# New orders of work on five queues in a transformer chain: attention, LayerNorms, fillers, second attention, down projection

### What is the reference?

```
ln(x)   = (x - mean(x)) / sqrt(var(x) + 1e-5)
x = x + block(ln(x))            # attention a, then an MLP, each with its own LayerNorm (gains, biases) and residual
x = x + ffn(ln(x))
x = x + attn_b(ln(x))
x = x + ffn(ln(x))

block(x): h = ln1(x); q = h@wq + bq (16 heads of 16); k, v = h@wkv + bkv (one head, shared)
          p = softmax(causal(q k^T / 4)); y = (p v)@wo + bo + x
          return gelu(ln2(y)@wfc + bfc)@wproj + bproj + y          # wfc 256x1024
attn_b(x): qkv = x@w_qkv^T + b; softmax(q k^T / 16) v, one head of 256; @w_out^T + b
ffn(x):   (silu(x@gate8 * gs) * (x@up8 * us)) @ down8 * ds         # 256x768, weights rounded to fp8
```

### Which lines change?

It moves work between queues and changes orders; apart from the number of pieces of some copies the same values are computed. x's second half is loaded by ScalarE's queue and `wo` ahead of `rows`. The selection copies stand behind each `hn`. Both queries come before the key selection; v and the second query come earlier on ScalarE. Attention's steps have another order, with `wfc` cut in quarters by output columns (`quarter`) and two of them split later. LayerNorm 2 takes both stats first, `bvo` is made there, and the wide product runs the high parts of two chunks first. The projection of half 0 comes first as a whole; `z` takes the place of `mqk` behind it, with two warming matmuls; `up`'s second chunk is undone on ScalarE and the last chunk of down is lifted and dropped around LayerNorm 3. In attention b `mqk` and `wvo` follow the feed-forward, `values_out(0)` stands ahead of `g`, the constants between the halves of the scores. The down product waits behind all of gate and up, with the low part behind the high part of each tile.

```diff
-            for i in range(HALVES):
-                load(f"x{i}", x_in[:, i, :], x[0, tokens(i), :])
+            load("x0", x_in[:, 0, :], x[0, tokens(0), :])
...
         def _(act):
+            act.dma_start(x_in[:, 1, :], x[0, tokens(1), :]).then_inc(E("loaded_x1"), 16)
...
+            act.wait_ge(E("k"), 1)
+            act.activation(v_t[VT, :], banks[3][VT, 0:S], ACT.Identity, bias=col["bkv"][VT, :]).then_inc(E("v_t"), 1)
             query(0)
+            query(1)
             act.wait_ge(E("selk"), 1)
...
             stack(1, 1)
             stack(3, 5)
             round_fc(0)
+            maxima(0, 0, 2, 0)
+            exps(0)
+            maxima(1, 2, 2, 0)
+            exps(1)
+            maxima(2, 4, 4, 0)
+            exps(2)
             round_fc(1)
-            maxima(0, 0, 4, 0)
-            exps(0, 1)
-            round_fc(2)
-            exps(2)
-            maxima(2, 0, 2, 1)
-            exps(3, 4)
-            maxima(3, 2, 2, 1)
-            exps(5, 6, 7, 8, 9, 10, 11)
+            exps(3, 4, 5, 6, 7, 8, 9, 10, 11)
...
+            turned_weights(0, 1)
+            turned_weights(1, 2)
+            round_fc(2)
             round_fc(3)
+            act.wait_ge(E("bvo_made"), 1)
+            act.activation(bvo[:, :], banks[7][:, 0:H], ACT.Copy).then_inc(E("bvo"), 1)
+            act.activation(scratch[:, :], ident[:, 0:1], ACT.Gelu_apprx_tanh)
...
             undo("gate", 0)
+            act.activation(scratch[:, :], ident[:, 0:1], ACT.Silu)
             undo("gate", 1)
             undo("up", 0)
...
             split(3, 0, 0)
             keep(0)
+            undo("up", 1)
             split(3, 1, 7)
             keep(1)
```

```diff
 # GpSimd
             variance_power(2, 0)
             variance_power(2, 1)
-            for name in ("gate", "up", "down"):
-                for c in range(2):
-                    drop_grid(name, c)
+            wfc_low(2)
+            wfc_low(3)
+            for name, c in (("gate", 0), ("gate", 1), ("up", 0), ("up", 1), ("down", 0)):
+                drop_grid(name, c)
             variance_power(3, 0)
             variance_power(3, 1)
+            drop_grid("down", 1)
+            pool.wait_ge(E("bvo"), 1)
+            pool.tensor_tensor(bvo[:, :], bvo[:, :], row["bout"], ALU.add).then_inc(E("bvo_bout"), 1)
             variance_power(4, 0)
             variance_power(4, 1)
 # VectorE
+                selections(i, *(((0, 2), (0, 1)), ((1,), (2,)))[i])
...
             stats(2, 0, wo_out[0])
-            lifted("gate", 0)
-            norm(2, 0, wo_out[0])
             dve.wait_ge(E("wo"), 2)
             stats(2, 1, wo_out[1])
...
+            norm(2, 0, wo_out[0])
+            norm(2, 1, wo_out[1])
...
             stats(3, 0, proj_out[0])
+            lifted("down", 1)
             norm(3, 0, proj_out[0])
             dve.wait_ge(E("proj"), 2)
             stats(3, 1, proj_out[1])
+            lift_on("down", 1)
+            norm(3, 1, proj_out[1])
             split_low(3, 0)
-            norm(3, 1, proj_out[1])
             split_second(3, 7, 5)
-            undo("up", 1)
```

```diff
 # TensorE
             query(0)
+            query(1)
             ...
-            query(1)
...
             for c in range(3):
                 project(0, c)
-            project(1, 0)
             project(0, 3).then_inc(E("proj"), 1)
-            for c in range(1, 3):
+            for c in range(3):
                 project(1, c)
-            project(1, 3).then_inc(E("proj"), 1)
-            for t in range(KT):
-                ins = accumulate([(banks[6][:, H * t:H * t + H], wqk[:, k, tile(t)], wqk[:, KT + k, :]) for k in range(KT)])
-            ins.then_inc(E("mqk"), 1)
             pe.wait_ge(E("hn_0"), 3)
             turn(0, hn[:, 0, :]).then_inc(E("T_0"), 1)
+            project(1, 3).then_inc(E("proj"), 1)
+            for t in range(KT):
+                accumulate([(banks[6][:, t:t + 1], wqk[:, KT + k, tile(t)], b[:, k:k + 1]) for k in range(KT)])
...
             pe.wait_ge(E("hn_1"), 3)
             turn_apart(7, 5, hn[:, 1, :]).then_inc(E("T_1"), 1)
+            warm(4, 2)
...
+                def down(t):
+                    for part, ok in ((mid_hi, "fhi"), (mid_lo, "flo")):
+                        pe.wait_ge(E(ok), SPLIT_BEFORE[n] + t + 1)
+                        for i in range(HALVES):
+                            pe.matmul(banks[DOWN[i]][:, 0:H], part[:, t, tokens(i)], w8["down"][:, t, :],
+                                      start=(t == 0 and ok == "fhi"), stop=False)
...
             gated(3, GU)
             for t in range(KT):
-                accumulate([(banks[1][:, t:t + 1], wqk[:, KT + k, tile(t)], b[:, k:k + 1]) for k in range(KT)])
...
+                ins = accumulate([(banks[0][:, H * t:H * t + H], wqk[:, k, tile(t)], wqk[:, KT + k, :]) for k in range(KT)])
+            ins.then_inc(E("mqk"), 1)
...
             turn(4, hn[:, 0, :]).then_inc(E("T_0"), 1)
+            warm(3, 1)
+            pe.wait_ge(E("hn_1"), 4)
+            turn_apart(2, 1, hn[:, 1, :]).then_inc(E("T_1"), 1)
...
+            values_out(0)
...
+            pe.wait_ge(E("g_act"), 1)
+            for i in range(HALVES):
+                scores_b(i, 0)
+            query_constant(0)
+            pe.wait_ge(E("g_dve"), 1)
+            for i in range(HALVES):
+                scores_b(i, 1).then_inc(E("sb"), 1)
             query_constant(1)
+            values_out(1)
```

More of the change, by code:

```diff
@@ L523, in _ @@
             stack(0, 0)
+            stack(2, 2)
             def head_pairs(i):
@@ L546, in _ @@
             maxima(0)
-            stack(2, 2)
             maxima(1)
@@ L604, in _ @@
             turned_heads(0, 3)
+            lifted("gate", 0)
+            dve.wait_ge(E("ta"), 3)
+            normalise(3, 1, 6, HEADS // 2, HEADS)
             turned_heads(1, 5)
@@ L646, in _ @@
+            dve.wait_ge(E("hi2_act"), 3)
+            affine2(1, 0, banks[2][:, tile(0)], in_full, "full2_dve")
+            dve.wait_ge(E("hi2_dve"), 1)
+            dve.wait_ge(E("full2_dve"), 2)
+            low2(1)
+            dve.wait_ge(E("full2_act"), 2)
             low2(0)
-            low2(1)
             lift_on("gate", 0)
-            lifted("gate", 1)
-            lift_on("gate", 1)
-            for name in ("up", "down"):
-                for c in range(2):
-                    lifted(name, c)
-                    lift_on(name, c)
+            for name, c in (("gate", 1), ("up", 0), ("up", 1), ("down", 0)):
+                lifted(name, c)
+                lift_on(name, c)
@@ L888, in _ @@
             turn_maxima(1, 0, 2)
+            scores(7)
             scores(8)
-            pe.wait_ge(E("max"), 7)
-            scores(9)
-            pe.wait_ge(E("v"), 1)
-            for t in range(2):
-                pe.wait_ge(E("cleared"), t + 1)
-                values(t, 7)
-            pe.wait_ge(E("m_act"), 2)
-            pe.wait_ge(E("exp"), 3)
+            pe.wait_ge(E("m_dve"), 1)
+            pe.wait_ge(E("exp"), 2)
             shifted(4)
-            shifted(5)
             pe.wait_ge(E("max"), 8)
             turn_maxima(1, 2, 2)
+            scores(9)
             scores(10)
-            pe.wait_ge(E("max"), 9)
-            scores(11)
-            for t in range(2, 4):
+            pe.wait_ge(E("exp"), 3)
+            shifted(5)
+            pe.wait_ge(E("v"), 1)
+            for t in range(4):
                 pe.wait_ge(E("cleared"), t + 1)
@@ L934, in _ @@
             ins.then_inc(E("ta"), 1)
+            pe.wait_ge(E("m_dve"), 4)
+            pe.wait_ge(E("exp"), 8)
+            shifted(10)
+            pe.wait_ge(E("cleared"), 6)
+            for t in range(4, 8):
+                ins = values(t, 3)
+            ins.then_inc(E("pv"), 1)
             pe.wait_ge(E("exp"), 9)
             shifted(11, masked=True)
+            pe.wait_ge(E("attn"), 1)
+            turn(5, attn[:, 0, :]).then_inc(E("ts0"), 1)
             pe.wait_ge(E("raw"), 2)
@@ L989, in _ @@
                 head_output(0, PROJ[0], k, last=False)
-            turn_weights(1, 6)
             pe.wait_ge(E("hn_0"), 2)
+            pe.wait_ge(E("bvo"), 1)
             turn(7, hn[:, 0, :]).then_inc(E("T_0"), 1)
+            pe.wait_ge(E("wqk"), 2)
+            pe.wait_ge(E("hn_1"), 2)
+            turn_apart(2, 6, hn[:, 1, :]).then_inc(E("T_1"), 1)
             residual(1, PROJ[1], base2)
@@ L1080, in gated @@
-                pe.wait_ge(E("down"), 2)
-                last = MT_FF - 1
-                for t in range(last):
-                    for j in range(HALVES):
-                        down(j, t, mid_hi, "fhi")
-                        if t > 0:
-                            down(j, t - 1, mid_lo, "flo")
-                for j in range(HALVES):
-                    down(j, last - 1, mid_lo, "flo")
-                    down_whole(j, last).then_inc(E(f"down_made_{j}"), 1)
-            pe.wait_ge(E("cur2"), 2)
@@ L1092, in _ @@
-            pe.wait_ge(E("mqk_kept"), 1)
-            pe.wait_ge(E("bvo"), 1)
+                pe.wait_ge(E("down"), 2)
```

(8 more changed lines are left out.)

283 lines of the change are left out of this document (121 added, 162 removed).

### Where does the old version spend its time?

One profiled execution on the slowest core, in us unless ns is written; L12 is line 12 of the kernel. 1 busy time (PEld: TensorE's weight loads), 2 busy tenths in 40 slices (PEclk: granted clock), 3 DMA queues, 4 the chain that ended last, 5 costly groups with the idle time before them and its releaser, 6 DMA issues.

```text
span 105.8 us, 1608 instructions; the slowest of 8 cores (100.8 to 105.8 us)
## 1 busy us (share of the span) xinstructions
PE 93.0 (88%) x595; PEld 73.2 (69%) x595; DVE 62.9 (60%) x162; ACT 50.0 (47%) x104; POOL 28.6 (27%) x48
## 2 busy tenths in 40 slices
PE   5979969999999996999998399999689998779970
PEld 2233657766675884998885299999568776279950
DVE  6743349696481698999954447838311146748741
ACT  6132554686652926368984345830320074138500
POOL 6650044993630051336352000003800000400000
PEclk9999999999999999999999967999985589999999
DMA  2589999989800000079792000000000000000002
GB/s 65 108 146 308 184 256 330 260 281 343 317 15 6 0 0 3 0 188 239 179 240 51 0 0 0 0 0 0 0 6 0 0 0 0 0 0 0 6 3 99
DMA packets 6008, 9.61 MB, mean 91 GB/s; under 512 B 752, under 2 KB 4080, under 8 KB 6000
## 3 DMA queue, kind: packets, MB, share of 16 engines
q1 hardware_dynamic: 5136, 7.15, 24.0%
q0 software_dynamic: 864, 2.36, 9.1%
HBM read 6.88 MB, written 0.26 MB: 68 GB/s over the span
## 4 chain that ended last, share of the span: by engine, by line
PE 73%; DVE 13%; DMA 3%; issue 3%; ACT 3%; POOL 2%; SPq 0%; DVEq 0%
PE bank L756 43%; PE bank L1071 4%; PE bank L838 3%; DMA x_in<-in_x 3%; PE bank L1131 3%; PE bank L849 3%; PE bank L830 2%; PE bank L767 2%; DVE hn L614 2%; POOL rstd L224 2%; PE bank L825 2%; DVE bnst L608 2%; PE bank L772 2%; PE bank L819 1%; PE bank L823 1%
## 5 line engine op out<-in xcount | busy, mean ns | idle before, releaser
L224 POOL TENSOR_TENSOR rstd<-mv,neg_half 128x1 f32<-128x1 f32 x8 | 5.4, 679 | 40.5 <-DVE mv L610 40.5
L536 DVE TENSOR_REDUCE m<-bank 128x2 f32<-128x512 f32 (+1 forms) x12 | 7.8, 686 | 2.1 <-PE bank L825 2.0
L691 DVE SCALAR_TENSOR_TENSOR probs<-bank,columns,probs 128x256 f32<-128x256 f32 x12 | 5.8, 484 | 5.4 <-ACT probs L434 3.8
L342 ACT ACTIVATE probs<-bank 128x512 f32<-128x512 f32 x12 | 7.0, 598 | 4.1 <-PE bank L838 3.2
L434 ACT ACTIVATE probs<-bank,columns 128x256 f32<-128x256 f32 x12 | 5.7, 477 | 6.4 <-PE bank L756 6.3
L762 PE MATMUL bank<-zeros_b 128*128 128x512 bf16 x19 | 7.5, 538 | 1.1 <-DVE zeros_b L468 1.1
L756 PE MATMUL bank<-in_hi,gate_8bit 128*128 128x256 f32 x24 | 5.4, 309 | 2.4 <-DVE up_8bit L590 1.8
L756 PE MATMUL bank<-wproj_raw,probs 128*128 128x256 f32 x32 | 7.1, 379 | 0.0
L756 PEld LDWEIGHTS bank<-wproj_raw,probs 128*128 128x128 f32 x32 | 6.0, 190 | 0.8
L756 PEld LDWEIGHTS bank<-in_hi,gate_8bit 128*128 128x128 f32 x24 | 4.2, 212 | 2.8 <-issue 2.8
L756 PE MATMUL bank<-in_lo,up_8bit 128*128 128x256 f32 x24 | 5.3, 305 | 0.0
(11 more groups left out here) (215 smaller groups left out, 246.4 us busy)
## 6 DMA issues: line engine op xcount, KB each, us to landing
wfc_raw<-in_wfc SPq DMA_DIRECT2D x1, 1024.0 KB, 8.8
wproj_raw<-in_wproj SPq DMA_DIRECT2D x1, 1024.0 KB, 18.9
gate_raw<-in_gate_w SPq DMA_DIRECT2D x1, 768.0 KB, 14.3
up_raw<-in_up_w SPq DMA_DIRECT2D x1, 768.0 KB, 16.8
down_raw<-in_down_w SPq DMA_DIRECT2D x1, 768.0 KB, 19.3
gate_raw<-gate_lift POOLq DMA_DIRECT2D x2, 384.0 KB, 3.5
up_raw<-up_lift POOLq DMA_DIRECT2D x2, 384.0 KB, 4.4
down_raw<-down_lift POOLq DMA_DIRECT2D x2, 384.0 KB, 4.1
```

Source lines behind the costliest of these rows:

```text
L224: pool.tensor_tensor(dst, src, neg_half[:, 0:dst.shape[1]], ALU.pow).then_inc(E(ok), 1)
L342: act.activation(probs[t], banks[ST[t % 3]][:, :], ACT.Exp, scale=HD ** -0.5)\
L536: dve.reduce_max(dst, src, axis=AX_X).then_inc(E("max"), 1)
L691: dve.scalar_tensor_tensor(out=full[:, t, :], in0=banks[pairs[t % 3][1]][:, 0:S], scalar=col["up_scale"][:, t:t + 1], in1=silu[:, t, :], o ...
```

### What were the times without the change?

| | |
|---|---|
| median of 3 runs | 108.67 us (108.59 to 108.93) |
| the profiled execution | 107.97 us, span of its slowest core 105.8 us |
| spans of the cores | 100.8 to 105.8 us |
| TensorE busy | 93.0 us, 88% of the span, 595 matmuls |
| VectorE busy | 62.9 us, 60% |
| ScalarE busy | 50.0 us, 47% |
| GpSimd busy | 28.6 us, 27% |
| chain that ended last | TensorE 73%, VectorE 13%, DMA 3%, issue 3%, ScalarE 3%, GpSimd 2% |

### Faster or slower?

Faster: a run takes 7.2% less time than it did.

The changed kernel takes 100.95 us (median of 4 runs, 100.84 to 101.22), the kernel before 108.80 beside it: a ratio of 0.928, 95% interval 0.925 to 0.932. The forecast was 100.7, within 98.8 to 104.0. The time is right; the sum behind it isn't right in each term, and its misses cancel.

What follows compares the result with a forecast made beforehand. Bound taken: the slowest core's work, mostly on TensorE, and its clock. 1.5 + 2.2 - 0.24 + 1.7 + 3.0 = 8.2 us off the span; with 2.2 outside, 0.7 to the median and 0.2 stalls, 100.7, range 98.8 to 104.0.

Steps and rivals of the forecast that it cites:

- x: Start of the kernel: loading x from two queues, with selection copies later, gains 0.15 us; bounds 0 and 0.6.
- Entry: Ahead of the first attention: queries together, v and both stacks first; first scores at 13.9 instead of 15.03, 1.1 earlier.
- Attention: First attention: new orders bring the last exponential to about 30.2 instead of 31.47, 1.3 earlier; bounds 0 and 1.8.
- Second LayerNorm: After the output product: hn_1 2.4 earlier, wide product near 40.2 instead of 41.76; 1.5 for everything up to there.
- rival 3: Up to the wide product nothing is kept; attention's maxima and exponentials and the Gelu load set it: 102.2, chance 0.10.
- Third LayerNorm: Between projection and gate and up: four waits go, gaining 2.2 us; bounds 1.0 and 2.6.
- rival 2: Before gate and up: ScalarE becomes the bound, its `up` rounding ending 1.2 late: 101.9, chance 0.10.
- First fall unchanged: First gate and up: the clock still falls on the slowest core, change 0; bounds 1.5 gained and 1.5 lost.
- rival 4: First gate and up: the clock fall there goes too, on all cores: 99.2, chance 0.04.
- down: Both feed-forwards: half 0 of the down product is out one short matmul (0.12) later each time, +0.24 us.
- Second attention and its clock: Second attention: new orders and fillers gain 1.7 us, bounds 0.5 and 2.2; avoiding the low clock gains 3.0, or zero.
- The signs of being wrong: Slowest core at half clock in second attention, second gate and up later than 85, or attention stage ending no earlier.

### Why was the prediction right, and where it wasn't?

- **x (0.15 forecast).** The sign was wrong on this core: the key product starts at 8.68 instead of 8.46. The Trainium skill ("DMA: Bandwidth & Descriptors", "Issuing engines are not separate DMA queues") says that a second issuer saves issue time alone. The runs agree that it adds no speed: the first half came 0.5 later, and the kernel's time didn't move by more than its interval.
- **Entry (1.1 with x).** The term is mis-sized: the first scores came 0.35 earlier on core 3 (14.68), and the orders bring 0.6 from the key product to the first scores. I had stepped core 3, and part of its 6.57 us there was slow matmuls, which no order takes away: the four of the key product took 1.89 us, where core 2 took 1.03. In the changed kernel they took 1.91 at a granted clock of 0.50; the row of before shows 1.00 beside the same slowness.
- **Attention (last exponential 1.3 earlier).** This step failed. It is 0.08 earlier on core 3, against 31.47. With the new entry the new orders alone bring nothing, and cost up to 0.2, on six cores (31.5 to 31.7 with the old ones, 31.72 with the new); they pay where `rows` comes late, and with the old entry they are 0.7 longer than the old ones to the last exponential (17.17 against 16.44). I had not priced `wo` ahead of `rows` at all.
- **Second LayerNorm.** hn_1 is 1.24 earlier instead of 2.4, and the wide product 0.44 instead of 1.5. But that miss is inherited. Counted from the last exponential, hn_1 gained 1.16 where 1.1 was forecast, and the wide product 0.36 (10.29 to 9.93) where it was 0.2. So the size of this step was right, and all that the front lacks was lost ahead of it. The account of what remains was not whole: beside the table load that I named stood TensorE's own product for bvo, moved there by the change, to which I gave no price. On the front as a whole the runs came nearest to rival 3.
- **Third LayerNorm (2.2).** 1.65 on core 3 (60.32 - 41.76 = 18.56 against 16.91). The missing 0.6 is the power beside `lift_on`, shown by moving that: then it is 16.29, a gain of 2.27. I had written that the power was covered by lift_on; in truth lift_on lengthened it. (The pieces that I listed, with 0.96 for lift_on, also add up to 3.4 and not to 3.1.) The tie of rival 2 wasn't one: 1.04 us of room.
- **First fall unchanged (0).** Right, 7.44 again, and rival 4 is refuted. Row against rule: the Trainium skill ("TensorE: Matmul & The Clock Gate", "Why this matters for your kernels") warns of idle gaps. Here the clock fell behind one-column matmuls with TensorE shown busy 2.00 of 2.00 and then idle for 0.45 us, and four warming matmuls among them kept it up (medians 1.0 us apart). With mqk in their place it stayed up over 0.85 us of idle time, and behind gate and up it fell with no idle time in the 2 us before. So the row stands against reading the fall as one of idle gaps. The second attention with its old orders doesn't tell the two apart: a third was idle there, and one-column matmuls stood in it. One reading of mine was off: in core 6's window from 70 to 72 us TensorE was already in wvo (from 70.22); the one-column matmuls, from 68.06, had just ended.
- **down (0.24).** 0.11 each time, as stepped.
- **Second attention and its clock (1.7 + 3.0).** 17.19 to 12.38 is 4.81, where 4.7 was forecast. The split holds too: at the high level 14.19 became 12.37, 1.8, and 3.0 is clock. Of the 1.8, 1.3 are the orders and 0.5 the fillers, which stuck out (12.88 with them exchanged). The clock term has two keepers, not one: the fillers (exchanged: 1.1 to 1.7 on some cores) and values_out(0) with the short hole (undone: 1.7 to 3.1).
- **The cancelling.** Front 0.44, third LayerNorm 1.65, down -0.11, second attention 4.81, from its last product to the second gate and up -0.03, the second down -0.11, and what lies behind the last VectorE operation -0.35 make 6.3 of span instead of 8.2. In return 1.7 us lie outside the span instead of 2.2, the median is 0.3 under the profiled execution where I had it 0.7 above, and the 0.2 for stalls goes: 99.5 + 1.7 - 0.3 = 100.9. That is luck, not knowledge: the offset of one execution to the median moves with how its slowest core fared.
- **The signs of being wrong.** One of three that I had named came true: the second gate and up starts at 86.58, later than 85. The attention stage ends only 0.08 earlier, all but a second one. The third stayed away: the slowest core shows no half clock in the second attention. By these signs the front was mispredicted, whatever the total says.

### What carries over to other kernels?

Look at the granted clock behind each filler, not only at whether the engine shows as busy: a few real matmuls between one-column ones cost nothing and took the low clock off the longest products. When a stage is stepped, step it on a core at the high level, and price what the queues in front deliver later: where `rows` came late here, the old order of attention cost 0.8 us and more. On eight cores the tail counts: an edit that speeds five cores and delays two brings nothing.

### What did the runs show of the hardware that I had not expected?

A power of one column on GpSimd took 1.16 us beside VectorE's 128x768 subtraction of 0.92 us and 0.55 when that was moved away; the later LayerNorms' other powers in the changed kernel took 0.55 to 0.68. x's first half was at VectorE some 0.5 us later from two queues (3.2 to 3.9) than from one (3.0 to 3.2). The clock fell behind one-column matmuls on a TensorE that was busy without a break (fillers exchanged), and stayed up over 0.85 us of idle time behind 256-column ones.
